# Attention's normalized tiles stored to HBM and keys read back in eight turned loads

## The diff under test

Every normalized tile of attention is now stored as it is to an HBM tensor `S_n2`, and `K` is filled by eight turned loads of 512 rows each. All eight are issued after the store of tile 30; the store of tile 31 stands behind the first three. In the second feed-forward part ScalarE's scaling of `xr` is cut into smaller pieces at other places, some of it after the copies, a sigmoid goes behind a copy, and VectorE's shifted add waits for half of the scaled columns only. Two of four late tiles of the third norm get another home and a semaphore of their own. Per-column semaphores of two weights are merged.

```diff
+    S_n2 = nc.dram_tensor("S_n2", [T, D], BF16, kind="Internal").ap()
...
-    xn3_late = [at(f"xn3_{k + 5}", 1024, BF16, aK + 8192 + 2048 * k) for k in range(4)]
+    xn3_late = [at(f"xn3_{k + 5}", 1024, BF16, aK + 8192 + 2048 * k) for k in range(2)]
+    xn3_late += [at(f"xn3_{k + 5}", 1024, BF16, aR2 + 28672 + 2048 * k) for k in (2, 3)]
...
-    def sp_keys(e, t):
+    def sp_n2(e, t):
         e.wait_ge(nrm_done[1], t + 1)
-        if t // 4 == 1:
+        e.dma_start(out=rows(S_n2, t), in_=n2_buf(t)[:]).then_inc(n2_st[t % 2], 16)
+
+    def sp_keys(e, b):
+
+        for k in range(2):
+            e.wait_ge(n2_st[k], 16 * (2 * b + 2))
+        if b == 0:
...
-        e.dma_start_transpose(out=K[:, t // 4, :, 128 * (t % 4):128 * (t % 4) + 128],
-                              in_=n2_buf(t)[:]).then_inc(kT_ld[t % 2], 16)
+        if b > 1:
+            e.wait_ge(K_ld[b % 2], 16 * (b // 2))
+        e.dma_start_transpose(out=K[:, b, :, :], in_=S_n2[S * b:S * b + S, :]).then_inc(K_ld[b % 2], 16)
...
-        sp_keys(e, NT - 2)
-        sp_keys(e, NT - 1)
+        sp_n2(e, NT - 2)
+        sp_keys(e, 0)
+        sp_keys(e, 1)
+        sp_keys(e, 2)
+        sp_n2(e, NT - 1)
+        for b in range(3, NB):
+            sp_keys(e, b)
...
     def pe_values(e, t):
-        e.wait_ge(kT_ld[t % 2], 16 * (t // 2 + 1))
+        e.wait_ge(K_ld[t // 4 % 2], 16 * (t // 8 + 1))
...
             elif what == "r" and i == 2:
-                e.wait_ge(n3_late_st, 64)
+                e.wait_ge(n3_late_st, 32)
                 dve_diff_all(e, NB + 1)
...
-        e.wait_ge(scaled_, 8 * (n - NB - 1))
+        e.wait_ge(scaled_, 8 * (n - NB - 2) + 4 * j + 4)
...
             if (q, p) == (0, 7):
                 for k in range(2):
-                    e.wait_ge(kT_ld[k], 16 * (NT // 2))
+                    e.wait_ge(n2_st[k], 16 * (NT // 2))
...
             if what == "v" and q == 1:
-                act_scaled(e, n + 1, 2, 5)
+                act_scaled(e, n + 1, 1, 3)
+            elif what == "k" and q == 0:
+                act_scaled(e, n, 6, 8)
             act_part(e, *c, 6)
...
-            if what != "v":
+            if what == "k":
                 act_direct(e, *c, 2)
-            if what == "v":
-                act_scaled(e, n + 1, 5 * q, 8 if q else 2)
+            elif what == "v" and q == 1:
+                act_scaled(e, n + 1, 3, 5)
             act_part(e, *c, 7)
+            if what == "r":
+                act_direct(e, *c, 2)
+            elif what == "v":
+                act_scaled(e, n + 1, 5 * q, 5 * q + 1)
```

More of the change, by code:

```diff
@@ L377, in build_program @@
     wk_ld = [sem(f"wk_ld{k}") for k in range(8)]
-    wr_ld = [sem(f"wr_ld{k}") for k in range(8)]
-    wv_ld = [sem(f"wv_ld{k}") for k in range(8)]
+    wr_ld, wv_ld = sem("wr_ld"), [sem("wv_ld0"), sem("wv_ld1")]
     g_ld = {k: sem(f"g{k}_ld") for k in "qkvo"}
@@ L382, in build_program @@
     x1_st = [sem(f"x1_st{k}") for k in range(XS)]
-    kT_ld = [sem(f"kT_ld{k}") for k in range(2)]
+    n2_st = [sem(f"n2_st{k}") for k in range(2)]
+    K_ld = [sem(f"K_ld{k}") for k in range(2)]
     xnf_ld = sem("xnf_ld")
@@ L404, in build_program @@
     n3_st = [sem(f"n3_st{k}") for k in range(2)]
-    n3_last_st, n3_late_st = sem("n3_last_st"), sem("n3_late_st")
+    n3_last_st, n3_late_st, n3_end_st = sem("n3_last_st"), sem("n3_late_st"), sem("n3_end_st")
     x2_ld = [sem(f"x2_ld{k}") for k in (2, 3)]
@@ L461, in sp_turn @@
                                   in_=xn1[m][:]).then_inc(xnf_ld, 16)
-    def sp_keys(e, t):
+    def sp_n2(e, t):
         e.wait_ge(nrm_done[1], t + 1)
-        if t // 4 == 1:
+        e.dma_start(out=rows(S_n2, t), in_=n2_buf(t)[:]).then_inc(n2_st[t % 2], 16)
[3 more added lines that the diff above has]
+        if b == 0:
             wait_full(e, ("k", 1, 7))
-        elif t // 4 == 2:
             wait_full(e, ("v", 0, 3))
-        elif t // 4 in (3, 4):
             e.wait_ge(edge_done, 2)
-        elif t // 4 == 5:
             for m in (2, 3):
@@ L474, in sp_keys @@
             e.wait_ge(add_done, 4)
-        elif t // 4 == 6:
+        elif b == 6:
             for k in (22, 23):
                 e.wait_ge(x1_st[k % XS], 16 * (k // XS + 1))
-        elif t // 4 == 7:
+        elif b == 7:
             wait_full(e, ("r", 6, 3))
-        e.dma_start_transpose(out=K[:, t // 4, :, 128 * (t % 4):128 * (t % 4) + 128],
-                              in_=n2_buf(t)[:]).then_inc(kT_ld[t % 2], 16)
+        if b > 1:
+            e.wait_ge(K_ld[b % 2], 16 * (b // 2))
+        e.dma_start_transpose(out=K[:, b, :, :], in_=S_n2[S * b:S * b + S, :]).then_inc(K_ld[b % 2], 16)
     def sp_ffn1(e):
@@ L485, in sp_ffn1 @@
             sp_x(e, t)
-        for k in range(6):
-            e.wait_ge(wv_ld[k], 16)
+        e.wait_ge(wv_ld[0], 96)
         for t in range(8, XS):
@@ L494, in sp_ffn1 @@
                 for t in range(2):
-                    sp_keys(e, t)
+                    sp_n2(e, t)
                     sp_x(e, XS + t)
             for m in (2, 3):
-                sp_keys(e, 4 * n - 4 + m)
+                sp_n2(e, 4 * n - 4 + m)
             for m in (2, 3):
@@ L503, in sp_ffn1 @@
             for m in range(2):
-                sp_keys(e, 4 * n + m)
+                sp_n2(e, 4 * n + m)
                 sp_x(e, 4 * n + 12 + m)
                 sp_turn(e, 4 * n + 10 + m)
-        sp_keys(e, NT - 2)
-        sp_keys(e, NT - 1)
+        sp_n2(e, NT - 2)
[5 more added lines that the diff above has]
+            sp_keys(e, b)
     def sp_probs(e, i):
@@ L547, in sp_xnf @@
                 e.wait_ge(n3_last_st, 48)
-            elif 3 <= t < 7:
-                e.wait_ge(n3_late_st, 64)
+            elif 3 <= t < 5:
+                e.wait_ge(n3_end_st, 32)
+            elif 5 <= t < 7:
+                e.wait_ge(n3_late_st, 32)
             elif t >= 0:
@@ L657, in pool_ffn1 @@
         for k in range(8):
-            pool_weights(e, "wr", F1["wr"], k, wr_ld[k])
+            pool_weights(e, "wr", F1["wr"], k, wr_ld)
         for t in range(4, 8):
@@ L661, in pool_ffn1 @@
             for k in (2 * t - 8, 2 * t - 7):
-                pool_weights(e, "wv", F1["wv"], k, wv_ld[k])
+                pool_weights(e, "wv", F1["wv"], k, wv_ld[k // 6])
         for t in range(8, 12):
@@ L710, in pool_x2 @@
             wait_full(e, ("O", i))
-            nm, h = (("wv", wv_ld), ("wr", wr_ld), ("wk", wk_ld))[i // 8 - 1]
-            pool_weights(e, nm, F2[nm], i % 8, h[i % 8])
+            k = i % 8
+            nm, h = (("wv", wv_ld[k // 6]), ("wr", wr_ld), ("wk", wk_ld[k]))[i // 8 - 1]
+            pool_weights(e, nm, F2[nm], k, h)
     def pool_n3(e, i):
@@ L716, in pool_n3 @@
         e.wait_ge(nrm_done[2], o + 1)
-        h = n3_last_st if i < 3 else n3_late_st if i < 7 else n3_st[o % 2]
+        h = n3_last_st if i < 3 else n3_end_st if i < 5 else n3_late_st if i < 7 else n3_st[o % 2]
         e.dma_start(out=S_n3[PAD + 128 * i:PAD + 128 * i + 128, :], in_=n3_buf(o)[:]).then_inc(h, 16)
@@ L812, in pe_start @@
             t.then_inc(at_bank[oc][1], 1)
-        for c in range(8):
-            e.wait_ge(wr_ld[c], 16)
+        e.wait_ge(wr_ld, 128)
         for m in range(4):
             pe_r(e, 0, m)
-        for c in range(8):
-            e.wait_ge(wv_ld[c], 16)
+        e.wait_ge(wv_ld[0], 96)
+        e.wait_ge(wv_ld[1], 32)
         for m in range(4):
@@ L836, in pe_r @@
             if n == NB:
-                for c in range(8):
-                    e.wait_ge(wr_ld[c], 32)
+                e.wait_ge(wr_ld, 256)
         b, f = wait_bank(e, ("r", n, m))
@@ L847, in pe_v @@
             if n == NB:
-                for c in range(8):
-                    e.wait_ge(wv_ld[c], 32)
+                e.wait_ge(wv_ld[0], 192)
+                e.wait_ge(wv_ld[1], 64)
         b, f = wait_bank(e, ("v", n, m))
@@ L904, in pe_product @@
         if p == 1:
-            for k in range(2):
-                e.wait_ge(kT_ld[k], 16 * (q + 1))
+            e.wait_ge(K_ld[q // 2 % 2], 16 * (q // 4 + 1))
         if q == 0:
@@ L1400, in dve_attention @@
                 wait_full(e, ("O", 0))
-                dve_weight_sums2(e, "rv"[i], (wr_ld, wv_ld)[i])
+                dve_weight_sums2(e, "rv"[i])
             elif what == "r" and i == 2:
-                e.wait_ge(n3_late_st, 64)
+                e.wait_ge(n3_late_st, 32)
                 dve_diff_all(e, NB + 1)
@@ L1409, in dve_attention, with dve_weight_sums2 @@
                 dve_gate(e, NB, i)
-    def dve_weight_sums2(e, what, landed):
+    def dve_weight_sums2(e, what):
         w = c3(F2["w" + what], 1024)
@@ L1415, in dve_weight_sums2 @@
         t1, t2_, t3, t4 = (t2[what][:, k] for k in range(4))
-        for c in range(8):
-            e.wait_ge(landed[c], 32)
+        if what == "r":
+            e.wait_ge(wr_ld, 256)
+        else:
+            e.wait_ge(wv_ld[0], 192)
+            e.wait_ge(wv_ld[1], 64)
         k = sums_before(what)
@@ L1634, in act_norm2 @@
             wait_full(e, ("k", NB - 1, 7))
```

(6 more changed lines are left out.)

## What the kernel has to compute

```python
def ffn(x, W_r, W_k, W_v, mu_r, mu_k):
    x_prev = concat([zeros, x[:, :-1]], axis=1)
    xr = mu_r * x + (1 - mu_r) * x_prev
    xk = mu_k * x + (1 - mu_k) * x_prev
    return sigmoid(xr @ W_r.T) * (square(relu(xk @ W_k.T)) @ W_v.T)

def attn(x, w_q, w_k, w_v, w_o):       # one head of width 1024, causal
    q, k, v = x @ w_q.T, x @ w_k.T, x @ w_v.T
    return (softmax(causal(q @ k.T / 32)) @ v) @ w_o.T

x = x + 0.5 * ffn(layernorm(x), ...)   # x: (8, 4096, 1024) float32
x = x + attn(layernorm(x), ...)
x = x + 0.5 * ffn(layernorm(x), ...)
```

## The kernel as it stood

| what | before |
|---|---|
| time, median of 3 runs (lowest to highest) | 1399.95 us (1399.5 to 1411.98) |
| the profiled execution's own time | 1409.65 us |
| its span on the slowest core (core 7); the other cores | 1408.1 us; 1396.0 to 1401.6 us |
| TensorE busy | 1366.5 us, 97% |
| VectorE, ScalarE, GpSimd busy | 807.7, 621.9, 302.2 us |
| TensorE busy in 90 to 360 us, in 388 to 486 us | 268.1 of 270 us, 97.4 of 98 us |
| TensorE busy in 1200 to 1300 us | 98.1 of 100 us |
| DMA busy share in 90 to 360, 360 to 388, 388 to 486 us | 0.64, 0.73, 0.19 |
| packets under 512 B, of all | 169968 of 201205 |

### Its profile

How to read it: one execution, slowest core, us unless ns; L and a number is a source line. 1 busy time by engine, 2 the same in 40 slices (tenths; PEclk the granted TensorE clock), 3 DMA queues, 4 the chain that set the end, 5 groups by cost and what they waited for, 6 DMA issues and landing times.

```text
span 1408.1 us, 22384 instructions; the slowest of 8 cores (1396.0 to 1408.1 us)
## 1 busy us (share of the span) xinstructions
PE 1366.5 (97%) x6784; PEld 657.9 (47%) x6784; DVE 807.7 (57%) x1558; ACT 621.9 (44%) x1081; POOL 302.2 (21%) x420
## 2 busy tenths in 40 slices
PE   4999999999999999999999999999999979999998
PEld 2444444444444444444444444444444435555554
DVE  5778888862465215334424435354565587778774
ACT  4636555544333324232332233233333447777774
POOL 5065555444300000001101101111332200000000
PEclk9999999999999999999999999999999989999999
DMA  9876767627750002343344434655687945544533
GB/s 198 164 179 153 175 167 154 142 79 139 161 91 1 1 0 49 91 118 91 90 98 98 106 82 105 127 139 115 155 185 186 133 94 91 92 79 77 118 51 70
DMA packets 201205, 156.51 MB, mean 111 GB/s; under 512 B 169968, under 2 KB 169968, under 8 KB 201088
## 3 DMA queue, kind: packets, MB, share of 16 engines
q1 hardware_dynamic: 175312, 76.31, 26.8%
q0 software_dynamic: 25312, 78.66, 25.1%
q10 hardware_dynamic: 464, 0.11, 0.0%
HBM read 76.65 MB, written 58.75 MB: 96 GB/s over the span
## 4 chain that ended last, share of the span: by engine, by line
PE 83%; DVE 7%; DMA 4%; issue 3%; ACT 2%; SPq 1%; POOL 1%; DVEq 0%; ACTq 0%; POOLq 0%
PE ps L950 16%; PE ps L971 15%; PE ps L938 8%; PE ps L761 8%; PE ps L774 7%; PE ps L1066 7%; PE ps L767 6%; PE ps L926 6%; PE ps L1049 5%; PE ps L884 4%; DMA S_n<-xn 2%; DVE xk L1105 1%; DMA xs<-x 1%; PE ps L894 1%; DVE xr L1105 1%
## 5 line engine op out<-in xcount | busy, mean ns | idle before, releaser
L971 PE MATMUL ps<-V,pT 128*128 128x512 bf16 x1056 | 233.1, 379 | 0.0
L950 PE MATMUL ps<-K,Q 128*128 128x512 bf16 (+3 forms) x1152 | 233.1, 361 | 0.0
L1777 ACT ACTIVATE pc<-ps,nmax 128x512 bf16<-128x512 f32 (+1 forms) x144 | 93.7, 651 | 272.6 <-DVE nmax L1347 187.0
L950 PEld LDWEIGHTS ps<-K,Q 128*128 128x128 bf16 x1152 | 110.7, 98 | 122.0 <-issue 0.2
L971 PEld LDWEIGHTS ps<-V,pT 128*128 128x128 bf16 x1056 | 102.4, 98 | 120.7
L761 PE MATMUL ps<-xk,wk 128*128 128x512 bf16 x640 | 145.1, 386 | 12.5 <-DVE xk L1105 11.6
L1373 DVE SCALAR_TENSOR_TENSOR x<-ps,linv,x 128x1024 f32<-128x1024 f32 x32 | 41.0, 1282 | 195.9 <-PE ps L971 195.3
L1344 DVE TENSOR_REDUCE cmax<-ps 128x1 f32<-128x512 f32 (+1 forms) x144 | 92.9, 645 | 86.6 <-PE ps L950 79.2
L774 PE MATMUL ps<-wv,relu 128*128 128x512 bf16 x624 | 137.9, 379 | 1.7 <-DVE r L1203 1.2
L767 PE MATMUL ps<-wr,xr 128*128 128x512 bf16 x576 | 127.1, 379 | 0.0
L609 POOL TENSOR_TENSOR rstd<-ve,half 128x1 f32<-128x1 f32 x96 | 66.0, 687 | 242.3 <-DVE ve L1081 240.8
(11 more groups left out here) (159 smaller groups left out, 1871.7 us busy)
## 6 DMA issues: line engine op xcount, KB each, us to landing
xs<-x SPq DMA_DIRECT2D x32, 512.0 KB, 6.1
S_x<-xs POOLq DMA_DIRECT2D x32, 512.0 KB, 3.6
x<-S_x SPq DMA_DIRECT2D x32, 512.0 KB, 3.9
out<-x POOLq DMA_DIRECT2D x32, 512.0 KB, 4.3
out<-r POOLq DMA_DIRECT2D x30, 512.0 KB, 6.9
S_n<-xn POOLq DMA_DIRECT2D x32, 256.0 KB, 5.8
wk<-wk POOLq DMA_DIRECT2D x16, 256.0 KB, 7.3
wr<-wr POOLq DMA_DIRECT2D x16, 256.0 KB, 10.7
```

Source lines behind the costliest of these rows:

```text
L950: t = e.matmul(bank(p)[:, 0:w], q3[:, k, 128 * (i % 4):128 * (i % 4) + 128], K[:, c, k, 0:w], start=(k == 0), stop=(k == 7 and c < len(wid ...
L971: t = e.matmul(bank(p + h), c3(pT[g % RING], 128)[:, j, :], V[:, 4 * c + j, 512 * h:512 * h + 512], start=(a == 0 and j == 0), stop=(a == ...
L1777: e.activation(pc[g % RING][:, 0:w], bank(b)[:, 0:w], AF.Exp, bias=nmax[s][:, c:c + 1], scale=0.03125, accum_out=csum[s][:, c:c + 1]).then ...
```

## Timing with the edit

The edit cost 4.1% of the run time.

| what | before | after |
|---|---|---|
| ratio of the times, after to before | | 1.041 (95% interval 1.037 to 1.045) |
| lowest run | 1399.43 us | 1452.45 us |
| profiled execution, spans of the 8 cores | 1396.0 to 1408.1 us | 1430.8 to 1450.9 us |
| granted TensorE clock, mean by core | 0.996 to 1.000 | 0.980 to 0.986 |

The changed kernel is 4% slower. The median of its four runs, 1509.08 us, holds executions that another disturbance made longer still, so the ratio above is taken from undisturbed runs.

A forecast was written before the change was run, and what follows sets the result against it. The prediction took TensorE, busy 97% of the span, to bound the kernel. Its terms, -3 - 1 - 0.5 + 3 + 1, summed to about -0.5 us, giving 1399.5 us, between 1393 and 1407.

The forecast's parts named there:

- the landing time of the first load: Before the value stage: first turned key load, issued near 375 us, lands 9.6 us later in the median, at 384 to 385.
- contention with the weight loads: At the key loads: each landing doubles to 20 us, value stage starts 10 us late, 1416 us; slower by over 1%: 9%.
- VectorE's sums start later: Before the value stage: sums on keys start about 8 us later, some 5 us idle absorbs part, about 3 us lost.
- the later blocks: Value stage: key blocks after the first come every 6 to 9 us and are used every 12 us.
- copies of partial products: Second feed-forward part: TensorE waits 4.4 us for ScalarE's copies; putting them first gains 3 us.
- The 7.8 us wait for the mixed keys: Second feed-forward part, core 7 only: two late tiles' new home gains the typical slowest core at most about 1 us.
- plain stores in place of turned loads: First feed-forward part: frees the DMA engines, but TensorE is busy 268.1 of 270 us, so gains 0.5 us at most.
- ScalarE's seventh copy: Value stage: it waits for the last tile's store, behind three loads in SyncE's queue; perhaps 1 us lost.

## Looking back

### Why the prediction was wrong

No change was forecast (1399.5 us, 1393 to 1407); the kernel became 4% slower, its lowest run 1452.45 us.

**The main cause.** The first of the eight turned key loads is issued at 373 to 374 us, with four 512 KB weight loads of GpSimd issued at the same moment and four more at 388 us, and beside GpSimd's loads a turned load almost stops. The first load landed 43.6 us after its issue on core 0 and 65.4 us on core 6, and TensorE stood still for 29.7 and 51.4 us ahead of the value stage. With all eight weight loads held until the keys had landed, and nothing else altered, no turned load took over 9.6 us to land, the wait vanished, and the kernel took 1398.1 us (ratio to the kernel before 0.9994, 0.9959 to 1.0028). With only the second four held it took 1413.3 us.

**The sum checks.** Core 6 spans 1450.9 us after and 1393.1 us with the old path of the keys and all else as changed: 57.8 us more. 51.4 us of it are the wait for the first load. 5.2 us are longer waits for VectorE's sums of weights (5.1 and 0.7 in place of 0.6): VectorE makes them only behind its sums on the keys. Another 3.3 us are clock: at a granted clock of 0.50 (1.2 GHz, down from 2.4 GHz after the idleness) the first eight matmuls behind the wait took 3.56 us in place of 1.89, and at 0.50 again behind the wait of 5.1 us the next four took 1.87 in place of 1.02 and eight more 2.71 in place of 1.89. About 2.1 us come off, as two kinds of waits in the first feed-forward part were shorter in this run (0.8 and 1.3 us). Together 57.8 us.

**The step that failed: the landing time of the first load.** The prediction took 9.6 us for it, the median of the eight turned loads from HBM that the old kernel had in its later stages, and added nothing for the weight loads beside it, though it named them. 43.6 to 65.4 us were measured, by core. The old kernel's trace had the price in three places. The nearest is in its own path of the keys, turned loads of 128 rows from SBUF, with a median of 3.2 us on core 7:

```profile
DMA to landing us min/median/max: 3.0/3.2/24.5
```

The maximum of 24.5 us and the next one, 23.7 us, are the loads issued at 337.4 and 339.0 us, beside GpSimd's eight weight loads for the fold of `M`, issued at 328 and 335 us. They landed about 3 us behind the last of those, and on every core such a pair took 22.6 to 25.1 us, seven times the median. The DMA view of core 7 in 329 to 345 us (issues, KB each, median us to landing; `gv` and `go` are the weights of that fold):

```profile
gv<-av POOLq DMA_DIRECT2D x4, 512.0 KB, 11.7
go<-ao POOLq DMA_DIRECT2D x4, 512.0 KB, 18.8
K<-xn SPq DMA_TRANSPOSE x2, 24.1
```

The second place is the very moment in question: the turned loads of the last two tiles, beside the same four weight loads at 375 us, landed after 9.0 and 16.5 us on core 7. The third is the row that the 9.6 us were read from, with a maximum of 41.1 us. That one load was issued at 1087.7 us, and its issue alone took 25.5 us; GpSimd's queue, full of stores, had 43.5% of the DMA engines' time in 1090 to 1128 us, and 18.0% in 900 to 925 us, around the first such load of that kernel, which landed after 9.4 us. The prediction did name contention with the weight loads as its way to the slower side, but priced it as a doubling to 20 us and gave it 9%. The factor measured is 4.5 to 7 (43.6 and 65.4 us against at most 9.6 us).

**Why a sharing of bandwidth was the wrong picture.** Plain loads of the same bytes at the same place took 1402.6 us, landed within 18.9 us on all cores, and on core 2 moved 236 GB/s in 396 to 416 us with the weight loads. The turned ones moved 37 GB/s with them in that stretch on core 6, the slowest, and there both queues lost: GpSimd's queue passed 96 packets, where it passed 508 beside the plain loads on core 2. Cutting the turned loads into 128 rows (1438.8 us) or taking them from SBUF (1437.1 us) ended some 14 us below the changed kernel's lowest run and left the collision. The Trainium skill (DMA: Bandwidth & Descriptors, Queues, rings and completion order) says that each DMA engine takes turns between its queues a packet at a time. Beside the plain loads the trace agrees: 508 packets of GpSimd's queue went with 504 of SyncE's. Beside the turned loads it was 96 with 1545, and both at a fraction of their pace, so a fair share cannot be assumed for such a pair, and its price has to come from a measurement.

**What was right.** VectorE's sums start later even with a quick load, and part of that is absorbed: with the weight loads held back, its wait before them was 4.7 to 7.3 us, and TensorE waited 0.5 to 2.5 us for the weight sums, by core, against 0.6 before: 1.9 us at most where 3 were forecast. With the weight loads held back the later blocks came in time, and even in the changed kernel no later one made TensorE wait. ScalarE's new order took away 3.9 of the 4.4 us that TensorE had waited for copies of partial products, where 3 were forecast. The 7.8 us wait for the mixed keys of the second feed-forward part stood on one core of the old kernel alone, and on no core of any profiled run with the two tiles' new home; no run moved the tiles by themselves, so that their home did it is argued, not shown. In the first feed-forward part TensorE of core 7 was busy for 269.3 of 270 us (268.1 before), so plain stores in place of turned loads brought at most about 1 us, where 0.5 was forecast.

**What was off.** The forecast had 1 us for ScalarE's seventh copy in the value stage, which waits for the last tile's store. With the weight loads held back no such wait reached TensorE. It is real where that store is slow: with plain loads beside the weight loads ScalarE of core 3 waited 4.2 us for it, and TensorE waited 0.8 to 2.3 us for ScalarE's copies on six cores. All these terms together are a few microseconds; against 57.8 they decide nothing.

### What to carry to other kernels

Before a turned DMA load is moved to another time, look at what GpSimd's DMA queue carries then, and take its price from the slowest such load in the trace with similar company, not from the median. When a row gives a median of 3.2 and a maximum of 24.5 us, or 9.6 and 41.1 us, find the maximum in the timeline and ask whether the new place is like it. Turned loads and GpSimd's bulk loads are best kept apart in time: here one wait in GpSimd's queue, ahead of loads that TensorE first used at 485 us in the old kernel, gave the whole loss back.

### What the runs showed of the hardware

A turned load from SyncE beside bulk weight loads from GpSimd (float32 in HBM to bfloat16 in SBUF) almost stops. It does so in two ways. While the first four weight loads ran (376 to 388 us of core 6), GpSimd's queue had 90.0% of the DMA engines' time and SyncE's 19.4%, with 67 packets a microsecond (805 in 12 us); the weight loads themselves took 6.3 to 20.3 us to land, little more than the 8.2 to 15.5 us on core 7 before. Later (396 to 416 us) SyncE's queue had 114.3% and still passed only 77 packets a microsecond in place of 801 at 111.7%, and the second four weight loads of core 6 landed after 34.2 to 53.8 us, where they took 7.5 to 15.0 us on core 7 before. That second loss is not the same on all cores: on core 0 these four took 15.6 to 25.7 us, and beside plain loads 19.4 to 37.4 us.

The collision needs neither the source in HBM nor a load of 512 rows, though the delay was longest with both. Plain loads of large packets do not show it. Whether it needs the turning itself or only the packets of under 512 B that come with it was not separated. Nor was it tried which property of GpSimd's loads it needs (the conversion, the queue, or the direction); the slow turned load of the old kernel at 1088 us stood beside stores. Nor is it shown why the cores differ so much under the same program (43.6 to 65.4 us).
